# A one-core recommender tower: hot ids spread by TensorE, tables on two queues, zero products ahead, a second bank

## The chip, the cores and the metric

The kernel runs on 1 core of one Trainium2 chip. The metric is the device time of one execution in microseconds (us), the median of 3 runs.

## The reference

For 512 samples, 32 features look up a row of 64 numbers each in 32 tables of 1,000 to 125,000 rows. For each of the 496 pairs of features a 64 x 64 matrix stands between the two rows, and the product is one number per sample and pair. These 496 numbers and 16 dense ones pass through three small layers.

```python
e = jnp.stack([tbl_0[ids[:, 0]], tbl_1[ids[:, 1]], ..., tbl_31[ids[:, 31]]], axis=1)
kp = jnp.einsum('bpe,fpe,bpf->bp', p, kernel, q)      # p, q: rows of the pair's two features
h = jnp.concatenate([z, dense_ctx], axis=1)
h = jnp.maximum(h @ W_top1 + b_top1, 0.0)
h = jnp.maximum(h @ W_top2 + b_top2, 0.0)
y = h @ W_top3
```

Everything is in 32 bits: float32 data, int32 ids.

## The kernel before, in words

The 32 features are taken in 16 couples. The row of a feature stands turned, its 64 elements on 64 partitions and the samples along the free axis, so that `x_t[:, c, :]` (128 x 512) holds couple c. TensorE multiplies it with the pair matrices (`k_sb`, sixteen chunks of 512 KB that SP loads); VectorE multiplies the result with the other feature's rows; and TensorE (row steps, `prod`) or ScalarE and GpSimd (unit steps, `turned`) sum over the 64 elements. The order of these steps and of the couples' arrivals is written by hand in the string `WORK`: it begins with couples 0, 1, 2, three row steps (r), couples 3 and 4, one row step, couple 5, eight row steps, couple 6, seven row steps, couple 7. The work after that is mostly TensorE's, with VectorE close behind it.

**Thirteen couples (2, 4, 5, 6, ..., 15) are gathered.** SP loads `ids_sb` (L274), and GpSimd issues 104 indirect transfers (L246), eight to a couple, in that order. So couple 2 needs the gathers 1 to 8, couple 4 those up to 16, couple 5 those up to 24, and couple 6 those up to 32. The gathered rows are turned by four TensorE transposes into the PSUM bank `t_ps` (L452), and ScalarE copies that to `x_t` (L319).

**Three couples (0, 1 and 3: the "hot" ones, `HOT`, six tables of 1000 rows) are looked up by matmul.** The rows of a table lie over 125 partitions, 8 to a partition (`hot_table`, loaded by ScalarE's queue in a part of 112 and one of 13 partitions, L312). The ids of the two features of a couple lie on all 128 partitions, copied there from DRAM (`hot_ids`, SP, L277: three transfers of 512 KB). For each of 8 chunks VectorE compares them with the row number (L368, "match"), which gives a one-hot matrix in one of 8 slots of `k_sb`. TensorE multiplies the table chunk with it (L441, two half-width products that lie side by side, and two records each), adding up in `t_ps`. Every step of a look-up is so one match and one pair of products. A match whose slot is still in use waits for the product (`hot_used`). A look-up waits until ScalarE has copied the couple before out of `t_ps` (`wait_x`, L435).

**SP's queue.** It issues ids, hot ids 0 and 1, weight chunk 0, hot ids 2, and the chunks 1 to 7. Then it waits for all 24 look-up steps, since the one-hot slots lie where the chunks 8 to 15 belong (L290). Then it issues all the rest at once: eight chunks, dense rows and layer weights, some 6.3 MB. Below this is called the second burst. The gathers share the 16 DMA engines with it.

Of the kernel before, what the change touches and what calls it, by code (L numbers as in the profile page):

```python
# [5 lines left out]
I32 = mybir.dt.int32  # L6
# [19 lines left out]
HOT_ROWS = 1000  # L26
HOT_CHUNKS = 8
HOT_PARTS = HOT_ROWS // HOT_CHUNKS
HOT_SPRAYED = HOT_PARTS // 16 * 16
HOT_FEATURES = [n for n in range(FEATURES) if TABLE_ROWS[n] == HOT_ROWS][:2 * len(HOT)]  # L30
COLD_FEATURES = [n for n in range(FEATURES) if n not in HOT_FEATURES]
# [117 lines left out]
def build(nc, ids, ids_hot, tables, kpairs, dense_rows, w1, b1, w2, b2, w3, out):  # L149
    ctx = ExitStack()  # L150
    with ctx:
# [3 lines left out]
        def sem(name):  # L155
            return ctx.enter_context(nc.semaphore(name))
# [23 lines left out]


        early = late[:, :, :, :].rearrange("p a b n -> p (a b) n")
        hot_ids = early[:, 0:2 * len(HOT), :].bitcast(I32)
        hot_table = early[:, 2 * len(HOT):4 * len(HOT), :].rearrange("p f (c e) -> p f c e", e=EMB)
        k_flat = k_sb[:, :, :].rearrange("p q n -> p (q n)")
        one_hot = k_sb[:, HOT_AT:CHUNKS, :].rearrange("p s (f b) -> p s f b", f=2)

        h2_t = prod[:, 0, :, :]
        h1_t = prod[:, 1:3, :, :].rearrange("p a b n -> p (a b) n")
# [11 lines left out]
        pick_ready = sem("pick_ready")  # L201
        gathered = [sem(f"gathered{n}") for n in range(len(GATHERED))]
        rows_numbered = sem("rows_numbered")
        hot_ids_in = [sem(f"hot_ids_in{n}") for n in range(len(HOT))]
        hot_table_in = [sem(f"hot_table_in{n}") for n in range(len(HOT))]
        hot_made = sem("hot_made")
        hot_used = sem("hot_used")
# [19 lines left out]
        y_sum = sem("y_sum")  # L227
        y_ready = sem("y_ready")
        y_out = sem("y_out")

        block = ctx.enter_context(nc.Block())

# [39 lines left out]
        @block.sync  # L272
        def _(sp):
            sp.dma_start(ids_sb[:, :, :], ids).then_inc(ids_in, 16)  # L274

            def load_hot(n):
                sp.dma_start(hot_ids[:, 2 * n:2 * n + 2, :],  # L277
                             ids_hot[n:n + 1, :, :].broadcast_to([P, 2, BATCH])).then_inc(hot_ids_in[n], 16)

            def load_k(q):  # L280
                sp.dma_start(k_sb[:, q, :], kpairs[q, :, :]).then_inc(k_in[q], 16)

            load_hot(0)
            load_hot(1)
            load_k(0)
            load_hot(2)
            for q in range(1, HOT_AT):
                load_k(q)

            sp.wait_ge(hot_used, HOT_CHUNKS * len(HOT))  # L290
# [12 lines left out]
            sp.dma_start(out, y_sb[0:P:STRIP, :]).then_inc(y_out, 16)  # L303
            sp.wait_ge(y_out, 16)

        @block.scalar
        def _(act):
            for n in range(len(HOT)):
                for h in range(2):
                    rows = tables[2 * HOT[n] + h].rearrange("(p c) e -> p c e", c=HOT_CHUNKS)  # L310
                    for first, last in ((0, HOT_SPRAYED), (HOT_SPRAYED, HOT_PARTS)):
                        act.dma_start(hot_table[first:last, 2 * n + h, :, :],  # L312
                                      rows[first:last, :, :]).then_inc(hot_table_in[n], 16)
            def copy_x(c):
                if c in HOT:
                    act.wait_ge(hot_used, HOT_CHUNKS * (HOT.index(c) + 1))
                else:
                    act.wait_ge(x_made, GATHERED.index(c) + 1)
                nc.scalar.activation(x_t[:, c, :], t_ps[:, :], COPY).then_inc(x_ready, 1)  # L319

            def reduce(u):

                c, n, b = UNIT_STEPS[u]
                act.wait_ge(turned_done, u + 1)
                act.wait_ge(z_turned_zeroed, 1)
                for i in range(UNIT_PAIRS):
                    t, k = divmod(i, 2 * UNIT)
                    block, row = unit_row(c, n, i)
                    products = turned[:, u % TURNED_SLOTS, t, k * EMB:(k + 1) * EMB]
                    last = nc.scalar.activation(products, products, COPY,  # L330
                                                accum_out=z_turned[block - ROW_BLOCKS + 1][:, b, row:row + 1])
                last.then_inc(reduced[0], 1)

            for kind, i in ACT_ORDER:
                if kind == "copy":
                    copy_x(i)
                else:
                    reduce(i)
            act.wait_ge(z_rows_made, 1)
            nc.scalar.activation(z_t[:, ROW_BLOCKS, :], t_ps[:, :], COPY).then_inc(z_rows_copied, 1)  # L340
            act.wait_ge(weights_in, 16 * (2 * BLOCKS + 3))
            for n in range(H1T):
                act.wait_ge(h1_sum, n + 1)
# [10 lines left out]
        def _(dve):  # L354
            nc.vector.memset(ident[:, :], 0.0).then_inc(zeroed, 1)
            nc.vector.memset(pick[:, :], 0.0).then_inc(pick_zeroed, 1)
            dve.wait_ge(pick_zeroed, 1)
            nc.vector.memset(pick[0:EMB, STRIP - 2:STRIP - 1], 1.0)
            nc.vector.memset(pick[EMB:P, STRIP - 1:STRIP], 1.0).then_inc(pick_ready, 1)

            def match(n):

                dve.wait_ge(hot_ids_in[n], 16)
                for c in range(HOT_CHUNKS):
                    made = n * HOT_CHUNKS + c
                    if made >= HOT_SLOTS:
                        dve.wait_ge(hot_used, made - HOT_SLOTS + 1)
                    nc.vector.tensor_scalar(one_hot[0:HOT_PARTS, made % HOT_SLOTS, :, :],  # L368
                                            hot_ids[0:HOT_PARTS, 2 * n:2 * n + 2, :],
                                            hot_row[0:HOT_PARTS, c:c + 1], None, IS_EQUAL).then_inc(hot_made, 1)  # L370

# [52 lines left out]
        def _(pe):  # L424
# [7 lines left out]
            def look_up(c):  # L432
                n = HOT.index(c)
                pe.wait_ge(hot_table_in[n], 64)
                if c >= 1:  # L435
                    wait_x(c - 1)
                for q in range(HOT_CHUNKS):
                    made = n * HOT_CHUNKS + q
                    pe.wait_ge(hot_made, made + 1)
                    for h in range(2):  # L440
                        last = nc.tensor.matmul(  # L441
                            t_ps[h * EMB:(h + 1) * EMB, :], hot_table[0:HOT_PARTS, 2 * n + h, q, :],
                            one_hot[0:HOT_PARTS, made % HOT_SLOTS, h, :],
                            start=(q == 0), stop=(q == HOT_CHUNKS - 1), tile_position=(0, h * EMB))
                    last.then_inc(hot_used, 1)
# [29 lines left out]
            def contract(g):  # L475
                if g == FIRST_STEP[STEPS[g][0]]:
                    wait_x(STEPS[g][0])
                wait_slot(g)
                if IS_UNIT[g]:
                    c, n, b = STEPS[g]  # L480
                    at = UNIT_AT[c, n]
# [192 lines left out]
```

## Time and profile before

| | us |
|---|---|
| median of 3 runs (lowest, highest) | 237.88 (236.68, 238.33) |
| the profiled execution's own time | 237.81 |
| its span, first to last instruction | 236.0 |
| TensorE busy in the span | 216.8 (92%) |
| VectorE busy | 172.1 (73%) |
| GpSimd busy (gather issues and sums) | 150.9 (64%) |

All times in the rows below count from the span's start. The profiled execution lasted 1.8 us longer than its span. L441 stands for line 441 of the kernel. PEld is the loading of weights into TensorE, and a letter q behind an engine's name means its instruction queue. A float32 matmul leaves two records.

### The profile page before, as it was taken

How to read it: one execution, taken by the hardware profiler on the slowest of the kernel's cores; microseconds unless marked ns; L12 is line 12 of the kernel's file. 1: busy time of each engine (PE TensorE's matmuls, PEld its weight loads, DVE VectorE, ACT ScalarE, POOL GpSimd, SP SyncE). 2: the span in 40 equal slices, each digit the busy share in tenths (PEclk: the TensorE clock that was granted, in tenths of full speed). 3: DMA queues.
4: the chain of work that ended last, by engine and by line, in shares of the span. 5: the costliest groups of instructions: out<-in, count | busy, mean ns of one | idle time of the engine just before them, and what ended most of it. 6: DMA issues, size and time to landing. Idle time of an engine off the chain costs nothing.

```text
span 236.0 us, 3846 instructions
## 1 busy us (share of the span) xinstructions
PE 216.8 (92%) x1056; PEld 76.1 (32%) x1056; DVE 172.1 (73%) x168; ACT 137.1 (58%) x1073; POOL 150.9 (64%) x200
## 2 busy tenths in 40 slices
PE   0498898989997989989999999999999899999995
PEld 0133333323333333323333332322323233334441
DVE  0967751877876897898899889899898989841000
ACT  0201202001100899999999999999999999600122
POOL 3777777777777777777777720388988988600000
PEclk9999999999999999999999999999999999999999
DMA  6999414999211111111111100000000000000000
GB/s 204 324 314 358 139 31 136 351 363 359 45 24 28 29 27 26 29 27 27 28 28 27 27 18 0 1 4 0 1 0 0 4 1 1 0 3 0 0 0 0
DMA packets 9177, 17.62 MB, mean 75 GB/s; under 512 B 2770, under 2 KB 3414, under 8 KB 9156
## 3 DMA queue, kind: packets, MB, share of 16 engines
q1 hardware_dynamic: 4904, 12.43, 15.5%
q0 software_dynamic: 3328, 3.41, 6.7%
q10 hardware_dynamic: 924, 1.54, 2.1%
q8 instruction: 8, 0.13, 0.2%
q14 instruction: 13, 0.11, 0.1%
HBM read 17.37 MB, written 0.00 MB: 74 GB/s over the span
## 4 chain that ended last, share of the span: by engine, by line
PE 68%; POOL 14%; issue 8%; DVE 4%; DMA 4%; ACT 0%; DVEq 0%
PE bil L497 25%; PE bil L486 17%; PE z_ps L512 14%; POOL x_rows L246 14%; PE bil L544 4%; PE bil L573 3%; DMA x_rows<-tbl_dram,ids_sb 3%; DVE prod L393 2%; PE t_ps L452 2%; PE bil L566 1%; DMA ids_sb<-ids_dram 1%; DVE turned L383 1%; DVE x_t L398 1%; PE z_ps L559 0%; ACT prod L348 0%
## 5 line engine op out<-in xcount | busy, mean ns | idle before, releaser
L330 ACT ACTIVATE turned<-turned 128x64 f32<-128x64 f32 x528 | 125.9, 239 | 14.3 <-DVE turned L383 14.3
L246 POOL DMA_INDIRECT x_rows<-tbl_dram,ids_sb x104 | 102.1, 982 | 34.0 <-issue 31.4
L393 DVE TENSOR_TENSOR prod<-bil,x_t 128x1024 f32<-128x1024 f32 x80 | 94.2, 1214 | 19.6 <-PE bil L497 19.6
L330 ACT ACTIVATION_READ_ACCUMULATOR turned<-turned 128x1 f32 x528 | 98.1, 186 | 0.0
L497 PE MATMUL bil<-x_t,k_sb 64*128 64x512 f32 x320 | 81.4, 614 | 1.3 <-DVE prod L393 1.2
L383 DVE TENSOR_TENSOR turned<-bil,x_rows 128x1024 f32<-128x1024 f32 x48 | 57.0, 1215 | 6.7 <-PE bil L486 6.6
L261 POOL TENSOR_TENSOR turned<-turned 128x512 f32<-128x512 f32 (+4 forms) x75 | 45.5, 607 | 18.0 <-DVE turned L383 13.3
L486 PE MATMUL bil<-k_sb,x_t 64*128 64x512 f32 x192 | 50.3, 619 | 2.4 <-DVE x_t L398 2.4
L497 PEld LDWEIGHTS bil<-x_t,k_sb 64*128 64x128 f32 x320 | 27.6, 185 | 46.9 <-issue 19.7
L512 PE MATMUL z_ps<-prod,pick 128*32 128x512 f32 x320 | 38.5, 598 | 0.0
L319 ACT ACTIVATE x_t<-t_ps 128x512 f32<-128x512 f32 x8 | 4.8, 598 | 50.7 <-PE t_ps L441 27.8
L441 PE MATMUL t_ps<-k_sb,late 125*64 125x512 f32 x96 | 23.8, 654 | 10.1 <-DMA late<-tbl_dram 9.4
L486 PEld LDWEIGHTS bil<-k_sb,x_t 64*128 64x128 f32 x192 | 16.2, 185 | 30.8 <-DVE turned L383 13.8
L368 DVE TENSOR_SCALAR k_sb<-late,hot_row 125x1024 f32<-125x1024 int32 x24 | 17.4, 750 | 9.0 <-DMA late<-ids_hot_dram 5.0
L512 PEld LDWEIGHTS z_ps<-prod,pick 128*32 128x32 f32 x320 | 8.4, 109 | 27.1 <-issue 22.6
L441 PEld LDWEIGHTS t_ps<-k_sb,late 125*64 125x64 f32 x96 | 8.0, 150 | 25.0 <-issue 21.7
L344 ACT ACTIVATE prod<-bil,b_sb 128x512 f32<-128x512 f32 x4 | 2.7, 687 | 19.3 <-PE bil L566 19.2
L452 PE MATMUL t_ps<-ident,x_rows 128*128 128x128 f32 x52 | 8.5, 286 | 2.5 <-ACT x_t L319 1.6
L544 PE MATMUL bil<-late 128*128 128x512 f32 x24 | 10.7, 597 | 0.0
L452 PEld LDWEIGHTS t_ps<-ident,x_rows 128*128 128x128 f32 x52 | 5.4, 140 | 13.0 <-issue 10.4
L403 DVE TENSOR_TENSOR late<-z_ps,late 128x512 f32<-128x512 f32 x3 | 2.0, 683 | 8.1 <-PE z_ps L559 8.1
L573 PE MATMUL bil<-prod,w_sb 128*128 128x512 f32 x16 | 7.0, 592 | 0.0
(28 smaller groups left out, 30.9 us busy)
## 6 DMA issues: line engine op xcount, KB each, us to landing
k_sb<-kpairs_dram SPq DMA_DIRECT2D x16, 512.0 KB, 11.9
x_rows<-tbl_dram,ids_sb POOLq DMA_INDIRECT x104, 2.4
late<-ids_hot_dram SPq DMA_DIRECT2D x3, 512.0 KB, 7.2
late<-tbl_dram ACTq DMA_DIRECT2D x6, 224.0 KB
late<-w_dram SPq DMA_DIRECT2D x4, 256.0 KB
late<-dense_rows_dram SPq DMA_DIRECT2D x3, 256.0 KB, 5.2
w_sb<-w_dram SPq DMA_DIRECT2D x4, 128.0 KB
late<-tbl_dram ACTq DMA_DIRECT2D x6, 26.0 KB
```

Of the source, the lines that this page charges most:

```text
L246: nc.gpsimd.indirect_dma_start(x_rows[:, c, n, half * EMB:(half + 1) * EMB], None, tables[2 * k + half], bass.IndirectOffsetOnAxis(ap=ids_ ...
L261: nc.gpsimd.tensor_tensor(products[:, :, 0:half], products[:, :, 0:half], products[:, :, half:2 * half], ADD).then_inc(halved, 1)
L330: last = nc.scalar.activation(products, products, COPY, accum_out=z_turned[block - ROW_BLOCKS + 1][:, b, row:row + 1])
L368: nc.vector.tensor_scalar(one_hot[0:HOT_PARTS, made % HOT_SLOTS, :, :], hot_ids[0:HOT_PARTS, 2 * n:2 * n + 2, :], hot_row[0:HOT_PARTS, c:c ...
L383: nc.vector.tensor_tensor(turned[:, k % TURNED_SLOTS, :, :], bil[:, g % BIL_SLOTS, :, :], x, MULT).then_inc(turned_done, 1)
L393: nc.vector.tensor_tensor(prod[:, k % PROD_SLOTS, :, :], bil[:, g % BIL_SLOTS, :, :], x, MULT).then_inc(prod_done, 1)
L441: last = nc.tensor.matmul(t_ps[h * EMB:(h + 1) * EMB, :], hot_table[0:HOT_PARTS, 2 * n + h, q, :], one_hot[0:HOT_PARTS, made % HOT_SLOTS, ...
L452: last = nc.tensor.transpose(t_ps[:, b * P:(b + 1) * P], x_rows[:, b, n, :], ident[:, :])
L486: last = nc.tensor.matmul(bil[:, g % BIL_SLOTS, t, :], x_t[rows, c, b * P:(b + 1) * P], k_flat[rows, at * P:(at + UNIT) * P], start=True, ...
L497: last = nc.tensor.matmul(bil[:, g % BIL_SLOTS, t, :], k_flat[rows, at * P:(at + 1) * P], x_t[rows, moving, :], start=True, stop=True, til ...
L512: last = nc.tensor.matmul(z_ps[strip * STRIP:(strip + 1) * STRIP, :], pick[:, STRIP - 2 - 2 * s:2 * STRIP - 2 - 2 * s], prod[:, k % PROD_S ...
L544: nc.tensor.matmul(bil[:, n // 2, n % 2, :], w1_sb[:, g, n * P:(n + 1) * P], z_t[:, g, :], start=(g == 0), stop=False)
```

## The change

- The ids of the six hot features come in one transfer of 4 partitions x 1024 numbers (16 KB), the first that ScalarE issues, into a part of `prod` that is still free. (Eight columns, of which the last two repeat the first.)
- VectorE converts them, six times one partition x 512, from int32 to float32 (CAST).
- TensorE multiplies each row with a column of ones: six products with one contraction row and 125 output partitions, into the `bil` banks, in the row groups 0, 32, 64, 96, 0, 32 of the array. ScalarE copies the three pairs to `hot_ids` (125 x 1024 float32 each), which VectorE's matches then read and wait for.
- Of the six tables only table 1 stays on ScalarE's queue. SP issues table 0, 2 and 3 ahead of weight chunk 0, and 4 and 5 behind it.
- TensorE first multiplies zeros with zeros, two products with 256 columns each (`WARM_UPS`), in a part of `x_t` that VectorE clears first.
- Couple 1 is looked up into the bank `z_ps` (`bank_of`) and waits no longer for the copy of couple 0. Couple 3 waits as before.

```diff
+QUADS = 4
+WARM_UPS = 2
+WARM_COLUMNS = 256
...
-            load_hot(0)
-            load_hot(1)
+            load_table(0)
+            load_table(2)
+            load_table(3)
             load_k(0)
-            load_hot(2)
+            load_table(4)
+            load_table(5)
             for q in range(1, HOT_AT):
                 load_k(q)
...
         def _(act):
+            act.dma_start(quad_ids[0:P:P // QUADS, :, :], ids_hot).then_inc(quad_ids_in, 16)
+            rows = hot_rows(1)
+            for first, last in ((0, HOT_SPRAYED), (HOT_SPRAYED, HOT_PARTS)):
+                act.dma_start(hot_table[first:last, 1, :, :], rows[first:last, :, :]).then_inc(hot_table_in[0], 16)
+
             for n in range(len(HOT)):
...
+                act.wait_ge(hot_ids_spread, n + 1)
+                nc.scalar.activation(hot_ids[0:HOT_PARTS, 2 * n:2 * n + 2, :], bil[0:HOT_PARTS, n, :, :],
+                                     COPY).then_inc(hot_ids_ready, 1)
+
...
+            dve.wait_ge(quad_ids_in, 16)
+            for f in range(2 * len(HOT)):
+                row = slice(f % QUADS * (P // QUADS), f % QUADS * (P // QUADS) + 1)
+                nc.vector.tensor_copy(quad_ids_f[row, f // QUADS, :],
+                                      quad_ids[row, f // QUADS, :]).then_inc(quad_ids_cast, 1)
+
             def match(n):
 
-                dve.wait_ge(hot_ids_in[n], 16)
+                dve.wait_ge(hot_ids_ready, n + 1)
...
             def look_up(c):
                 n = HOT.index(c)
                 pe.wait_ge(hot_table_in[n], 64)
-                if c >= 1:
+                if c >= 2:
                     wait_x(c - 1)
...
-                            t_ps[h * EMB:(h + 1) * EMB, :], hot_table[0:HOT_PARTS, 2 * n + h, q, :],
+                            bank_of(c)[h * EMB:(h + 1) * EMB, :], hot_table[0:HOT_PARTS, 2 * n + h, q, :],
...
+            pe.wait_ge(zeros_ready, 1)
+            for _ in range(WARM_UPS):
+                nc.tensor.matmul(z_ps[:, 0:WARM_COLUMNS], zeros[:, 0:P], zeros, start=True, stop=True)
+
+            pe.wait_ge(ones_ready, 1)
+            for f in range(2 * len(HOT)):
+                at = f % QUADS * (P // QUADS)
+                pe.wait_ge(quad_ids_cast, f + 1)
+                last = nc.tensor.matmul(bil[0:HOT_PARTS, f // 2, f % 2, :], ones[at:at + 1, 0:HOT_PARTS],
+                                        quad_ids_f[at:at + 1, f // QUADS, :], start=True, stop=True,
+                                        tile_position=(at, 0))
+                if f % 2:
+                    last.then_inc(hot_ids_spread, 1)
```

TensorE's row at the start of the program, before (L441 are the look-ups, L452 the transposes of a gathered couple, L497 row steps; x32 are the look-ups of couples 0 and 1 together):

```order
L441 MATMUL t_ps<-k_sb,late 64x512 x32
L452 MATMUL t_ps<-ident,x_rows 128x128 x4
L497 MATMUL bil<-x_t,k_sb 128x512 x6
L441 MATMUL t_ps<-k_sb,late 64x512 x16
L452 MATMUL t_ps<-ident,x_rows 128x128 x4
```

And now (L571 zeros, L577 the spread ids, L480 look-ups, L491 transposes, L539 row steps):

```order
L571 MATMUL z_ps<-x_t 128x256 x2
L577 MATMUL bil<-prod 125x512 x6
L480 MATMUL t_ps<-k_sb,late 64x512 x16
L480 MATMUL z_ps<-k_sb,late 64x512 x16
L491 MATMUL t_ps<-ident,x_rows 128x128 x4
L539 MATMUL bil<-x_t,k_sb 128x512 x6
L480 MATMUL t_ps<-k_sb,late 64x512 x16
L491 MATMUL t_ps<-ident,x_rows 128x128 x4
```

Eight products stand ahead of the look-ups, and the second look-up writes another bank; the rest keeps its order.

SP's row up to the wait for the look-ups, before:

```order
L274 DMA ids_sb<-ids_dram 128x128
L277 DMA late<-ids_hot_dram 128x1024 x2
L281 DMA k_sb<-kpairs_dram 128x1024
L277 DMA late<-ids_hot_dram 128x1024
L281 DMA k_sb<-kpairs_dram 128x1024 x8
```

And now (L302 tables, L306 weight chunks; the last of the eight waits for the look-ups, before and now):

```order
L297 DMA ids_sb<-ids_dram 128x128
L302 DMA late<-tbl_dram 112x512
L302 DMA late<-tbl_dram 13x512
L302 DMA late<-tbl_dram 112x512
L302 DMA late<-tbl_dram 13x512
L302 DMA late<-tbl_dram 112x512
L302 DMA late<-tbl_dram 13x512
L306 DMA k_sb<-kpairs_dram 128x1024
L302 DMA late<-tbl_dram 112x512
L302 DMA late<-tbl_dram 13x512
L302 DMA late<-tbl_dram 112x512
L302 DMA late<-tbl_dram 13x512
L306 DMA k_sb<-kpairs_dram 128x1024 x8
```

Ten transfers of tables have taken the place of three of ids.

## Rows read from the trace of the kernel before

**Rows 1.** The page: busy time, and tenths of 40 slices of the span (5.9 us each).

```profile
PE 216.8 (92%) x1056; PEld 76.1 (32%) x1056; DVE 172.1 (73%) x168; ACT 137.1 (58%) x1073; POOL 150.9 (64%) x200
...
PEclk9999999999999999999999999999999999999999
DMA  6999414999211111111111100000000000000000
```

**Rows 2.** Waits of TensorE: for whom, us in total, times, longest.

```profile
PE t_ps L441 <- DMA late<-tbl_dram: 9.4, 1, 9.4
...
PE t_ps L452 <- DMA x_rows<-tbl_dram,ids_sb: 0.9, 1, 0.9
```

**Rows 3.** The chain that ended last, its first 60 us: start, us, what.

```profile
0.74 3.19 DMA ids_sb<-ids_dram
...
20.27 0.94 POOL x_rows L246
...
36.84 0.94 POOL x_rows L246
...
38.09 0.94 POOL x_rows L246
...
46.84 6.15 DMA x_rows<-tbl_dram,ids_sb
```

**Rows 4.** Timeline of TensorE: start, us, line, operation, records [idle before].

```profile
9.39 9.66 PE L441 MATMUL t_ps<-k_sb,late 125*64 125x512 f32 x32 [9.39 <-DMA late<-tbl_dram]
...
19.79 7.09 PE L441 MATMUL t_ps<-k_sb,late 125*64 125x512 f32 x32 [0.73 <-issue]
...
39.42 1.13 PE L497 MATMUL bil<-x_t,k_sb 64*128 64x512 f32 x4
40.48 0.66 PE L452 MATMUL t_ps<-ident,x_rows 128*128 128x128 f32 x4
...
50.19 1.92 PE L512 MATMUL z_ps<-prod,pick 128*32 128x512 f32 x16
53.03 0.66 PE L452 MATMUL t_ps<-ident,x_rows 128*128 128x128 f32 x4 [0.92 <-DMA x_rows<-tbl_dram,ids_sb]
```

**Rows 5.** Line 441, 9 to 14.5 us: records, ns min/median/max.

```profile
L441 PE MATMUL t_ps<-k_sb,late x12: 1044/1059/1116, 9.4 to 13.7; 125*64 125x512 f32 x12
```

**Rows 6.** Line 441, 15 to 19 us, likewise.

```profile
L441 PE MATMUL t_ps<-k_sb,late x20: 592/592/634, 14.5 to 18.5; 125*64 125x512 f32 x20
```

**Rows 7.** Timeline of VectorE: the matches.

```profile
6.29 6.08 DVE L368 TENSOR_SCALAR k_sb<-late,hot_row 125x1024 f32<-125x1024 int32 x9 [5.00 <-DMA late<-ids_hot_dram]
...
14.80 5.04 DVE L368 TENSOR_SCALAR k_sb<-late,hot_row 125x1024 f32<-125x1024 int32 x6 [0.94 <-PE t_ps L441]
20.97 6.69 DVE L368 TENSOR_SCALAR k_sb<-late,hot_row 125x1024 f32<-125x1024 int32 x8 [1.13 <-PE t_ps L441]
```

**Rows 8.** Timeline of GpSimd: gathers 1, 4, 5, 10 and 11.

```profile
4.21 1.09 POOL L246 DMA_INDIRECT x_rows<-tbl_dram,ids_sb  x1 [2.58 <-DMA ids_sb<-ids_dram]
...
8.18 1.02 POOL L246 DMA_INDIRECT x_rows<-tbl_dram,ids_sb  x1 [0.30 <-issue]
9.50 1.02 POOL L246 DMA_INDIRECT x_rows<-tbl_dram,ids_sb  x1 [0.30 <-issue]
...
16.83 1.41 POOL L246 DMA_INDIRECT x_rows<-tbl_dram,ids_sb  x1 [0.30 <-issue]
18.55 1.41 POOL L246 DMA_INDIRECT x_rows<-tbl_dram,ids_sb  x1 [0.30 <-issue]
```

**Rows 9.** Timeline of SP's queue: the first transfer of the second burst.

```profile
38.11 0.33 SPq L281 DMA_DIRECT2D k_sb<-kpairs_dram  x1
```

**Rows 10.** Gathers (line 246) issued at 36.5 to 38 us.

```profile
DMA to landing us min/median/max: 2.3/2.4/2.4
```

**Rows 11.** Gathers (line 246) issued at 9 to 14 us.

```profile
DMA to landing us min/median/max: 6.4/6.7/6.9
```

**Rows 12.** Groups by line and shape: copies by ScalarE.

```profile
L319 ACT ACTIVATE x_t<-t_ps 128x512 f32<-128x512 f32 x8 | 4.8, 598 | 50.7 <-PE t_ps L441 27.8 <-PE t_ps L452 22.9
```

More of the change, by code:

```diff
@@ L182, in build @@
         early = late[:, :, :, :].rearrange("p a b n -> p (a b) n")
-        hot_ids = early[:, 0:2 * len(HOT), :].bitcast(I32)
+        hot_ids = early[:, 0:2 * len(HOT), :]
         hot_table = early[:, 2 * len(HOT):4 * len(HOT), :].rearrange("p f (c e) -> p f c e", e=EMB)
@@ L186, in build @@
         one_hot = k_sb[:, HOT_AT:CHUNKS, :].rearrange("p s (f b) -> p s f b", f=2)
+        quad_ids = prod[:, 0, :, :].bitcast(I32)
+        quad_ids_f = prod[:, 1, :, :]
+        ones = prod[:, 2, 0, 0:P]
+        zeros = x_t[:, COUPLES - 1, 0:WARM_COLUMNS]
         h2_t = prod[:, 0, :, :]
@@ L203, in build @@
         rows_numbered = sem("rows_numbered")
-        hot_ids_in = [sem(f"hot_ids_in{n}") for n in range(len(HOT))]
+        quad_ids_in = sem("quad_ids_in")
+        zeros_ready = sem("zeros_ready")
+        ones_ready = sem("ones_ready")
+        quad_ids_cast = sem("quad_ids_cast")
+        hot_ids_spread = sem("hot_ids_spread")
+        hot_ids_ready = sem("hot_ids_ready")
         hot_table_in = [sem(f"hot_table_in{n}") for n in range(len(HOT))]
@@ L229, in build, with hot_rows, bank_of @@
         y_out = sem("y_out")
+        def hot_rows(f):
+            return tables[2 * HOT[f // 2] + f % 2].rearrange("(p c) e -> p c e", c=HOT_CHUNKS)
+        def bank_of(c):
+            return z_ps[:, :] if c == HOT[1] else t_ps[:, :]
         block = ctx.enter_context(nc.Block())
@@ L274, in _, with load_table @@
             sp.dma_start(ids_sb[:, :, :], ids).then_inc(ids_in, 16)
-            def load_hot(n):
-                sp.dma_start(hot_ids[:, 2 * n:2 * n + 2, :],
-                             ids_hot[n:n + 1, :, :].broadcast_to([P, 2, BATCH])).then_inc(hot_ids_in[n], 16)
+            def load_table(f):
+                rows = hot_rows(f)
+                for first, last in ((0, HOT_SPRAYED), (HOT_SPRAYED, HOT_PARTS)):
+                    sp.dma_start(hot_table[first:last, f, :, :],
+                                 rows[first:last, :, :]).then_inc(hot_table_in[f // 2], 16)
             def load_k(q):
                 sp.dma_start(k_sb[:, q, :], kpairs[q, :, :]).then_inc(k_in[q], 16)
-            load_hot(0)
-            load_hot(1)
+            load_table(0)
+            load_table(2)
+            load_table(3)
             load_k(0)
-            load_hot(2)
+            load_table(4)
+            load_table(5)
             for q in range(1, HOT_AT):
@@ L307, in _ @@
         def _(act):
+            act.dma_start(quad_ids[0:P:P // QUADS, :, :], ids_hot).then_inc(quad_ids_in, 16)
+            rows = hot_rows(1)
+            for first, last in ((0, HOT_SPRAYED), (HOT_SPRAYED, HOT_PARTS)):
+                act.dma_start(hot_table[first:last, 1, :, :], rows[first:last, :, :]).then_inc(hot_table_in[0], 16)
             for n in range(len(HOT)):
[L309 to L313, printed above, removed]
+                act.wait_ge(hot_ids_spread, n + 1)
+                nc.scalar.activation(hot_ids[0:HOT_PARTS, 2 * n:2 * n + 2, :], bil[0:HOT_PARTS, n, :, :],
+                                     COPY).then_inc(hot_ids_ready, 1)
             def copy_x(c):
@@ L318, in copy_x @@
                     act.wait_ge(x_made, GATHERED.index(c) + 1)
-                nc.scalar.activation(x_t[:, c, :], t_ps[:, :], COPY).then_inc(x_ready, 1)
+                nc.scalar.activation(x_t[:, c, :], bank_of(c), COPY).then_inc(x_ready, 1)
             def reduce(u):
@@ L354, in _ @@
         def _(dve):
+            nc.vector.memset(zeros, 0.0).then_inc(zeros_ready, 1)
             nc.vector.memset(ident[:, :], 0.0).then_inc(zeroed, 1)
+            nc.vector.memset(ones, 1.0).then_inc(ones_ready, 1)
             nc.vector.memset(pick[:, :], 0.0).then_inc(pick_zeroed, 1)
@@ L478, in contract @@
                 wait_slot(g)
+                if g == 0:
+                    pe.wait_ge(hot_ids_ready, len(HOT))
                 if IS_UNIT[g]:
@@ L651 @@
         "ids": ids.reshape(BTILES, P, FEATURES).transpose(1, 0, 2),
-        "ids_hot": ids[:, hot_columns].T.reshape(len(HOT), 2, BATCH),
+        "ids_hot": ids[:, hot_columns + hot_columns[:-len(hot_columns) % QUADS]].T.reshape(
+            -1, QUADS, BATCH).transpose(1, 0, 2),
         **{f"tbl_{n}": np.asarray(inputs[f"tbl_{n}"]) for n in range(FEATURES)},
```

## The prediction, made before the changed kernel ran

> **What bounds the kernel now.** Read the page first [rows 1]: TensorE is busy 216.8 of 236.0 us, and from the sixth slice on it is nearly full. So the change, which touches only the start, is worth what it moves the point at which TensorE's unbroken work begins, if nothing else holds that point. Then the waits of TensorE [rows 2]: 9.4 us until the first hot tables are in, and a single wait for a gather, 0.9 us. Then the chain [rows 3]. It doesn't run through the look-ups. It goes from the ids (0.74 us, landed 3.19 later) through GpSimd's gather issues one after the other, up to gather 32 at 46.84, its landing 6.15 us later, and the transposes of couple 6 at 53.03 [rows 4]; from there it is TensorE's. So two lines run side by side up to 53 us: TensorE's own (tables, three look-ups, rows), which arrives 0.9 us before the other, and the gathers. Whatever brings TensorE forward by more than 0.9 us has to bring the gathers forward too, or it becomes waiting.
>
> Couple 5 needs gather 24. Before, that was issued at 36.84 [rows 3] and landed 2.4 later [rows 10], at 39.2, and TensorE came to it at 40.48 [rows 4]: 1.2 us of slack. From there TensorE worked through to 52.11 (50.19 and 1.92) without a pause: 11.6 us. These two numbers, when gather 24 lands and 11.6, make the new time.
>
> **What paces the gathers.** The gather issues are 1.25 us apart (36.84 to 38.09) [rows 3]. From gather 4 to 5, with VectorE's matches back to back (9 in 6.08 us, one each 0.67), it is 1.32; from 10 to 11 it is 1.72 [rows 8], with matches that wait for TensorE and come 0.86 apart (6 in 5.04 us) [rows 7]. In both cases a gather spans two matches: 2 x 0.67 and 2 x 0.86. Gather 12 at 20.27 falls in VectorE's pause before 20.97 and takes 0.94 again, while the transfers are as dense as before (slices of 9) [rows 1]. So the matches delay the gathers, not the traffic. Altogether 23 issues from gather 1 to 24 took 36.84 - 4.21 = 32.6 us where 23 x 1.25 = 28.8 would do: 3.9 us lost. The Trainium skill ("GPSIMD Engine Reference", Specifications) says that GpSimd shares its SBUF interfaces with VectorE and contends with VectorE's instructions in a 2-port mode; the trace agrees by these cadences.
>
> **The change, part by part.**
>
> Ids: 1.5 MB of copied ids leave the queues. The small transfer is issued at about 0.74. Its landing isn't in the trace: 2.3 at least (the fastest gather) [rows 10], 3.2 at most (the ids) [rows 3]; I take 2.6, so 3.3. Six casts of 1 x 512: nearest is half a match, 0.34 each (bound: a whole one, 0.67). The second is done at 4.1. The spread products are at the slow level at first. A look-up step of two side-by-side products took 7.09/8 = 0.89 at the fast level, twice that is 1.7. If the products of different row groups run side by side, the first pair is done at 5.9; if not, at 7.6; I take the first, since look-up pairs do. ScalarE's copy of 512 elements takes 598 ns [rows 12]; for 1024 that bounds it by 0.6 and 1.2, and I take 1.0, since most of it should grow with the elements. First match: 7.1 (7.1 to 9.5), against 6.29. This part alone is 0.8 us later.
>
> Tables: before, the first four table transfers shared the queues with 1.5 MB of ids and weight chunk 0. Now about 0.9 MB stands ahead of or beside tables 0 and 1. They can't set the start before the first one-hot matrix, at 7.9, unless they land after it (bounds: 3.9, when the ids ahead of them landed, and 9.4 as before); I take 7.9. TensorE starts 1.5 us earlier.
>
> Zeros: two products of 256 columns, about 1.7 us of TensorE in its wait, which cost nothing. The records of the first look-up took 1059 ns [rows 5] until 14.5 us and 592 after [rows 6]: the 1.2 and the 2.4 GHz level, though the page prints a full clock throughout. At the slow level the first look-up pair took 9.66 us where the second took 7.09 [rows 4] (one look-up is 8 steps of two products, 32 records). So 2.6 us is all that an early fast clock can give. Zeros and spread products run from 1.2 to 8 us with one gap; I take a third of the loss as left, 0.9 (bounds 0 and 2.6).
>
> Second bank: the step from the first look-up to the second was 19.79 - 19.05 = 0.7 us; it goes.
>
> Sum on TensorE's line: start 7.9; two look-ups 7.1 + 0.9 + 7.0 = 15.0, so 22.9. Before, the second ended at 26.88, and 11.2 us later, at 38.11, SP began the second burst [rows 9]. That stretch (couple 2, three rows, the third look-up) keeps its length: the burst now begins at 34.1, and TensorE is ready for couple 5 at 36.5 (40.48 - 38.11 = 2.4 later). That line is 4.0 us earlier.
>
> Sum on the gathers' line: with one-hot slots for 8 steps and TensorE starting 0.8 us behind VectorE, the 24 matches hardly wait. Match i (from 0) can begin at 0.67 i, and its slot is free at 0.8 + 0.86 (i - 7), which is the earlier of the two up to i = 27; with 0.9 us of slow clock in the first steps, up to i = 22. So they run through in 16 us. So 12 gathers lose 0.07 each, 0.9, and I add 0.7 for casts and the last matches: 1.6 instead of 3.9. Gather 24 is issued at 4.21 + 28.8 + 1.6 = 34.6, which is 2.3 earlier. But that is 0.5 us into the second burst, not 1.3 before it. The landing is then between 2.4 [rows 10] and 6.15 (gather 32, 8.7 us into the burst; another full stretch had 6.7 [rows 11]). Requests of the burst have yet to pile up; I take 5.0, nearer to the loaded row. Landed at 39.6, couple 5 begins at 39.7, 0.8 earlier. Then 11.6 us: 51.3. Gather 32, issued 10 us after gather 24, lands at 44.6 + 6.15 = 50.8: not late. So couple 6 comes at 51.3 instead of 53.03: 1.7 us, of which 0.9 is the wait removed. Of TensorE's 4.0 us the rest becomes a wait of 3 us before couple 5.
>
> Behind couple 6 nothing changes; no gather was waited for there, and they are all earlier. The profiled execution took 237.81 (median of the runs 237.88): **forecast 236.1.**
>
> **Rivals.**
>
> (a) *The clock falls in the new wait.* Between the row step before couple 5 (at 39.42 before [rows 4]) and the rows behind its transposes TensorE has nothing but the transposes for some 4 us. The trace of before shows no such pause behind the first look-up; its pauses are of 0.7 and 0.9 us [rows 4]. If the clock drops to the 1.2 GHz level there, the rows behind it pay what the first look-up paid, 2.6 us (9.66 against 7.09): 236.1 + 2.6 = 238.7. For it: the pause is new. Against it: it may be just too short, and with a later burst shorter still. The Trainium skill ("TensorE: Matmul & The Clock Gate", Why this matters for your kernels) says that pauses between bursts of matmuls put the clock back to half rate; no stretch here shows it inside the program.
>
> (b) *The earlier burst hits the gathers (slower).* If the matches slow the gathers as before (they wait for slots, or float input changes their pace), gather 24 stays at 36.84, but now 2.7 us inside the burst, and lands after 6.15 instead of 2.4: 43.0 instead of 39.2. Couple 5 then begins at 43.1, couple 6 at 54.7, 1.7 us later than before: 239.5. TensorE's pause grows to 6.6 us, and with the fall of the clock it is 242.1; I put the case at 240.8. It decides for a loss once gather 24 lands after 53.0 - 11.6 - 0.1 = 41.3, that is, once it is issued inside the burst and after 41.3 - 6.15 = 35.2. Against it: the cadence of 1.32 [rows 8] with matches back to back.
>
> (c) *More comes through.* Gather 24 misses the burst (landing 2.4 to 3.5) and the clock stays up: couple 5 at 37.5 to 38, couple 6 as gather 32 lets it, near 50: 234.8.
>
> (d) *It does not do what it says.* The ids' long way (transfer, cast, product, copy) or row groups that don't overlap start the look-ups at 9.4 or later, with the clock as slow as before: the burst begins about 1 us before the old time, and couple 6 0 to 0.9 us: 237.5.
>
> **Chances.** Forecast 0.48 (own range 235.2 to 237.0), (a) 0.24, (b) 0.10, (c) 0.10, (d) 0.08. About 1%, 2.4 us, is what a measurement of this kernel can tell from no change. Faster by over 1% means under 235.5: (c) and a little more than a third of the forecast, as its landing bound is wide: 0.10 + 0.18 = 0.28. Slower by over 1% means over 240.2: most of (b) and the tail of (a): 0.09. The rest is 0.63. The range reaches from (c) to past (a): 234.4 to 239.2.
>
> **What would show it.** Right: first product of a look-up near 7.9 us, second look-up with no pause before it, matches 0.67 apart through all 24, gather issues 1.32 apart up to 23 us, gather 24 at 34 to 35, SP's burst near 34, a wait of TensorE for a gather before couple 5, couple 6's transposes near 51.3, and the same 183 us from there. The forecast is wrong if gather 24 is issued after 35.5, if rows behind couple 5 show records over 1000 ns, or if couple 5 doesn't wait at all.

## The result, and the profile after

The changed kernel took 235.93 us (median of 14 runs, 234.86 to 236.76) against 237.93 (14 runs): a ratio of 0.9917, with a 95% interval of 0.9901 to 0.9933, so 2.0 us faster. The forecast was 236.1. The profiled execution took 236.08 us, its span 234.3 (before: 237.81 and 236.0).

The waits of TensorE after the change (for whom, us in total, times, longest), against [rows 2]:

```profile
PE z_ps L571 <- DVE x_t L386: 1.2, 1, 1.2
PE t_ps L491 <- DMA x_rows<-tbl_dram,ids_sb: 0.9, 1, 0.9
PE bil L577 <- DVE prod L397: 0.5, 1, 0.5
...
PE t_ps L480 <- DVE k_sb L407: 0.3, 1, 0.3
```

The 9.4 us for the tables are gone. The wait for a gather is still one, and still 0.9 us. Where it stands is shown by TensorE's timeline of the changed kernel, against [rows 4] (L480 look-ups, L491 transposes, L539 rows, L554 sums):

```profile
1.19 2.08 PE L571 MATMUL z_ps<-x_t 128*128 128x256 f32 x4 [1.19 <-DVE x_t L386]
3.74 4.67 PE L577 MATMUL bil<-prod 1*125 1x512 f32 x12 [0.47 <-DVE prod L397]
8.69 9.45 PE L480 MATMUL t_ps<-k_sb,late 125*64 125x512 f32 x32 [0.28 <-DVE k_sb L407]
17.96 7.05 PE L480 MATMUL z_ps<-k_sb,late 125*64 125x512 f32 x32
...
38.61 0.66 PE L491 MATMUL t_ps<-ident,x_rows 128*128 128x128 f32 x4
...
48.32 1.92 PE L554 MATMUL z_ps<-prod,pick 128*32 128x512 f32 x16
51.18 0.66 PE L491 MATMUL t_ps<-ident,x_rows 128*128 128x128 f32 x4 [0.94 <-DMA x_rows<-tbl_dram,ids_sb]
```

Couple 5's transposes (38.61) have no wait ahead of them, couple 6's (51.18) have the same 0.94 as before. Couple 6 begins 1.85 us earlier, and the span ends 1.7 earlier. The first look-up still takes 9.45 us (before 9.66); the second follows it at once. It begins only 0.7 us earlier than before (8.69 against 9.39), and what it waits for now is its first one-hot matrix.

The other line, in the changed kernel's chain of its first 60 us, against [rows 3]:

```profile
0.74 1.94 DMA ids_sb<-ids_dram
...
14.96 1.02 POOL x_rows L269
...
19.36 1.41 POOL x_rows L269
...
34.96 0.94 POOL x_rows L269
...
44.96 6.17 DMA x_rows<-tbl_dram,ids_sb
```

The ids landed after 1.94 us instead of 3.19, which alone moves all gathers 1.25 us forward. Gather 24 was issued at 34.96 (before 36.84), gather 32 at 44.96, landing 6.17 later, as before. The cadence of 1.41 us issues with their 0.30 between is still there. VectorE's matches in the changed kernel show why, against [rows 7]:

```profile
7.55 11.38 DVE L407 TENSOR_SCALAR k_sb<-late,hot_row 125x1024 f32<-125x1024 f32 x16 [1.27 <-ACT late L342]
19.11 6.69 DVE L407 TENSOR_SCALAR k_sb<-late,hot_row 125x1024 f32<-125x1024 f32 x8 [0.17 <-PE z_ps L480]
```

The last eight again come 0.86 apart, waiting for slots. SP's second burst begins at 36.24 instead of 38.11:

```profile
36.24 0.33 SPq L306 DMA_DIRECT2D k_sb<-kpairs_dram  x1
```

So TensorE's own line gained 1.87 us (38.61 against 40.48) and the gathers' line 1.88, by coincidence the same.

### The profile page after: what moved, and what is told of

Read it like the earlier page. It is cut to its first block, busy times and chain, and to the rows that moved or that the text cites. A ratio compares the mean times of both kernels' runs of the same rounds, so it can differ in the third digit from the quotient of the medians.

```text
span 234.3 us, 3888 instructions
## 1 busy us (share of the span) xinstructions
PE 223.2 (95%) x1072; PEld 80.1 (34%) x1072; DVE 175.4 (75%) x176; ACT 140.1 (60%) x1076; POOL 150.1 (64%) x200
## 4 chain that ended last, share of the span: by engine, by line
PE 69%; POOL 14%; issue 8%; DVE 4%; DMA 3%; ACT 0%; DVEq 0%
PE bil L539 25%; PE bil L528 17%; PE z_ps L554 14%; POOL x_rows L269 14%; PE bil L600 4%; PE bil L629 3%; DMA x_rows<-tbl_dram,ids_sb 3%; DVE prod L432 2%; PE t_ps L491 2%; PE bil L622 1%; DVE turned L422 1%; DMA ids_sb<-ids_dram 1%; DVE x_t L437 1%; PE z_ps L615 0%; ACT prod L379 0%
## 5 line engine op out<-in xcount | busy, mean ns | idle before, releaser
L539 PE MATMUL bil<-x_t,k_sb 64*128 64x512 f32 x320 | 81.5, 615 | 1.3 <-DVE prod L432 1.2
L539 PEld LDWEIGHTS bil<-x_t,k_sb 64*128 64x128 f32 x320 | 27.7, 186 | 46.9 <-issue 19.5
L554 PE MATMUL z_ps<-prod,pick 128*32 128x512 f32 x320 | 38.5, 598 | 0.0
L350 ACT ACTIVATE x_t<-t_ps 128x512 f32<-128x512 f32 x7 | 4.2, 597 | 40.9 <-PE t_ps L491 23.0
L407 DVE TENSOR_SCALAR k_sb<-late,hot_row 125x1024 f32<-125x1024 f32 x24 | 17.2, 757 | 2.3 <-ACT late L342 1.3
L554 PEld LDWEIGHTS z_ps<-prod,pick 128*32 128x32 f32 x320 | 8.4, 109 | 27.1 <-issue 22.6
L480 PE MATMUL t_ps<-k_sb,late 125*64 125x512 f32 x64 | 16.5, 676 | 0.3 <-DVE k_sb L407 0.3
L491 PE MATMUL t_ps<-ident,x_rows 128*128 128x128 f32 x52 | 8.5, 286 | 2.5 <-ACT x_t L350 1.6
L491 PEld LDWEIGHTS t_ps<-ident,x_rows 128*128 128x128 f32 x52 | 5.4, 140 | 13.1 <-issue 10.4
L480 PEld LDWEIGHTS t_ps<-k_sb,late 125*64 125x64 f32 x64 | 5.3, 156 | 12.1 <-issue 9.8
L480 PE MATMUL z_ps<-k_sb,late 125*64 125x512 f32 x32 | 7.0, 592 | 0.0
```

What stands on the lines that cost most here:

```text
L480: last = nc.tensor.matmul(bank_of(c)[h * EMB:(h + 1) * EMB, :], hot_table[0:HOT_PARTS, 2 * n + h, q, :], one_hot[0:HOT_PARTS, made % HOT_S ...
L491: last = nc.tensor.transpose(t_ps[:, b * P:(b + 1) * P], x_rows[:, b, n, :], ident[:, :])
L539: last = nc.tensor.matmul(bil[:, g % BIL_SLOTS, t, :], k_flat[rows, at * P:(at + 1) * P], x_t[rows, moving, :], start=True, stop=True, til ...
L554: last = nc.tensor.matmul(z_ps[strip * STRIP:(strip + 1) * STRIP, :], pick[:, STRIP - 2 - 2 * s:2 * STRIP - 2 - 2 * s], prod[:, k % PROD_S ...
```

## The experiments

Ratios are to the kernel before, timed on the same chip beside each run; the changed kernel itself has 0.9917.

### Without the zeros, and with one bank

```diff
-WARM_UPS = 2
+WARM_UPS = 0
```

> The changed kernel without its two products of zeros. Theory G (couple 6 is held by the landing of gather 32, TensorE's own line has 0.9 us of slack): the first look-up ends 0 to 0.9 us later, couple 6 still begins near 51.2, time 235.9 +- 0.3. Rival Z (the zero products bring the clock up earlier and that is what was gained): the records over 1000 ns last longer, the first look-up takes over 10 us, the time rises by 0.5 to 1.5.

Measured: 235.98 us, ratio 0.9923 (0.9892 to 0.9953). Theory G holds: the zeros are worth nothing that can be told from noise. The first look-up of this kernel:

```profile
8.71 9.76 PE L480 MATMUL t_ps<-k_sb,late 125*64 125x512 f32 x32 [0.29 <-DVE k_sb L407]
```

Then the second bank is taken away, with the zeros kept:

```diff
-            return z_ps[:, :] if c == HOT[1] else t_ps[:, :]
+            return t_ps[:, :]
...
-                if c >= 2:
+                if c >= 1:
                     wait_x(c - 1)
```

> The changed kernel with couple 1 looked up into t_ps again, behind the copy of couple 0. Theory G: the second look-up begins 0.7 later, TensorE's wait for the gather of couple 6 shrinks from 0.9 to 0.2, time unchanged within 0.3. Rival B (the second bank is a gain of its own): 0.7 us slower.

Measured: 236.52 us, ratio 0.9945 (0.9924 to 0.9965), 0.7 us above the changed kernel's ratio, though the intervals overlap. Neither expectation is met cleanly. The expected part is there: TensorE's wait before couple 6 fell to 0.5. But gather 24 came at 35.79, 0.8 later than in the changed kernel, and a second wait for a gather, of 0.5, stands before couple 7. Most of the 0.8 isn't the work of the edit, which can act only behind the first look-up, at 18 us: gather 5 was already 0.65 us late. Gather 5 in the changed kernel, then gathers 5 and 24 and the start of the second burst in this one:

```profile
8.33 1.02 POOL L269 DMA_INDIRECT x_rows<-tbl_dram,ids_sb  x1 [0.30 <-issue]
```
```profile
8.98 1.01 POOL L269 DMA_INDIRECT x_rows<-tbl_dram,ids_sb  x1 [0.32 <-issue]
...
35.79 0.94 POOL L269 DMA_INDIRECT x_rows<-tbl_dram,ids_sb  x1 [0.30 <-issue]
```
```profile
37.08 0.33 SPq L306 DMA_DIRECT2D k_sb<-kpairs_dram  x1
```

So one trace can't price the bank here; the run with the late burst below does it better.

### Twelve slots

```diff
-HOT_SLOTS = 8
+HOT_SLOTS = 12
...
-                elif q >= HOT_AT + BLOCKS:
+                elif HOT_AT + BLOCKS <= q < HOT_AT + 2 * BLOCKS:
```

> The changed kernel with 12 one-hot slots instead of 8 (four weight chunks move from the first stretch to the second burst). Theory M (matches that wait for slots pace the gathers): all 24 matches run 0.67 apart, the five gathers of 1.41 us take 1.02, gather 24 is issued near 33.0 instead of 34.96, gather 32 near 43.0; couple 6 is then bound by TensorE's line, 0.9 earlier, 235.0. Rival T (traffic of the transfers slows the gather issues): gather issues keep 1.41 or change with the traffic that ends earlier, not with the matches.

Measured: 234.94 us, ratio 0.9888 (0.9858 to 0.9918). VectorE's timeline of this kernel, then GpSimd's with the issue of gather 24:

```profile
7.53 16.22 DVE L407 TENSOR_SCALAR k_sb<-late,hot_row 125x1024 f32<-125x1024 f32 x24 [1.27 <-ACT late L342]
```
```profile
32.95 0.94 POOL L269 DMA_INDIRECT x_rows<-tbl_dram,ids_sb  x1 [0.30 <-issue]
```

All 24 matches ran 0.67 apart, and gather 24 came at 32.95: theory M, to 0.05 us. The edit also moves four weight chunks, so the traffic of the first stretch changes with it; the next experiment tests the matches alone. Couple 6 began at 49.15 without a wait, 2.0 us earlier than in the changed kernel: 0.9 is the wait, and most of the rest is a first look-up that took 8.45 instead of 9.45 us in this execution, which the edit doesn't explain. The median fell by 1.0 as expected (by 0.7 if the ratios are compared, whose intervals overlap). A new wait of 0.9 us stands before couple 7: the burst, now longer, still slows the gathers' landings.

### The match-like instructions added where the queues rest

```diff
+                if g == 2:
+                    ...
+                    for flat, columns, count in ((prod_flat, 1024, 4), (turned_flat, 1408, 3)):
+                        for n in range(count):
+                            nc.vector.tensor_scalar(flat[0:HOT_PARTS, n * columns:(n + 1) * columns],
+                                                    x_flat[0:HOT_PARTS, 0:columns],
+                                                    hot_row[0:HOT_PARTS, 0:1], None, IS_EQUAL).then_inc(extra, 1)
+                    dve.wait_ge(extra, 7)
```

> The changed kernel with seven match-like instructions more in VectorE's pause before couple 3's rows (31 to 37 us), where the transfers are at rest: four of 125 x 1024, then three of 125 x 1408, back to back, results unused. Theory M (a gather spans two matches): gathers beside the first four are 1.32 apart, beside the three longer ones about 1.7 to 1.8 (two of some 0.86 each), and 1.25 before and after. Rival T (traffic slows the gathers): 1.25 throughout.

VectorE, then GpSimd, in this kernel's timeline:

```profile
31.14 2.73 DVE L465 TENSOR_SCALAR prod<-x_t,hot_row 125x1024 f32<-125x1024 f32 x4
33.79 2.67 DVE L465 TENSOR_SCALAR turned<-x_t,hot_row 125x1408 f32<-125x1408 f32 x3
```
```profile
30.18 0.94 POOL L270 DMA_INDIRECT x_rows<-tbl_dram,ids_sb  x1 [0.30 <-issue]
31.43 1.27 POOL L270 DMA_INDIRECT x_rows<-tbl_dram,ids_sb  x1 [0.30 <-issue]
33.00 1.02 POOL L270 DMA_INDIRECT x_rows<-tbl_dram,ids_sb  x1 [0.31 <-issue]
34.33 1.39 POOL L270 DMA_INDIRECT x_rows<-tbl_dram,ids_sb  x1 [0.30 <-issue]
36.02 1.26 POOL L270 DMA_INDIRECT x_rows<-tbl_dram,ids_sb  x1 [0.30 <-issue]
37.58 0.94 POOL L270 DMA_INDIRECT x_rows<-tbl_dram,ids_sb  x1 [0.31 <-issue]
```

The traffic meanwhile, in the windows from 31 to 34 and from 34 to 36.4 us (busy us and counts of TensorE, weight loads, VectorE, ScalarE, GpSimd; the last three numbers are granted clock, DMA share, GB/s):

```profile
31.00:34.00 3.00, 3.00 (x16) 1.00 (x14) 3.00 (x6) 0.00 (x0) 2.39 (x3) 1.00 0.12 22
34.00:36.40 2.40, 2.40 (x12) 0.57 (x8) 2.40 (x3) 0.00 (x0) 1.79 (x3) 1.00 0.09 14
```

From 33.00 to 34.33, beside the short instructions, the issues are 1.33 apart; from 34.33 to 36.02, beside the long ones, 1.69; before and behind them 1.25. The DMA engines are 9 to 12% busy there, so the instructions of VectorE do it, and not the traffic: theory M. The intervals at the two edges, from 31.43 and from 36.02, are 1.57 and 1.56; the theory doesn't give these sizes, and the first is longer than the 1.32 expected.

The one timed execution of this kernel took 238.75, a microsecond more than the kernel before (237.75, also one execution), and for a reason that had been rival (b) and (a). Gather 24 was issued at 36.02 instead of 34.96, only 0.4 us ahead of the burst, and its issue lasted 1.26 us. The burst, and TensorE around couple 5:

```profile
36.46 0.33 SPq L307 DMA_DIRECT2D k_sb<-kpairs_dram  x1
```
```profile
40.75 0.73 PE L502 MATMUL t_ps<-ident,x_rows 128*128 128x128 f32 x4 [1.85 <-DMA x_rows<-tbl_dram,ids_sb]
41.41 5.28 PE L550 MATMUL bil<-x_t,k_sb 64*128 64x512 f32 x16
```

It landed 4.7 us after its issue; TensorE waited, and the 16 records behind couple 5 took 5.28 instead of 3.70. Three more windows of this kernel say why:

```profile
38.00:41.00 3.00, 1.15 (x6) 0.32 (x5) 1.22 (x1) 0.47 (x1) 2.39 (x3) 1.00 1.01 361
41.20:44.60 3.40, 3.40 (x10) 1.52 (x10) 1.06 (x1) 0.60 (x1) 2.67 (x3) 0.50 0.96 350
44.70:48.00 3.30, 3.30 (x26) 0.99 (x22) 3.04 (x4) 0.00 (x0) 2.39 (x4) 1.00 1.02 376
```

The granted clock was 0.50, the 1.2 GHz level, right behind the pause, and cost 1.6 us.

### One gather more in front

```diff
+            nc.gpsimd.indirect_dma_start(
+                turned[:, 0, 0, 0:EMB], None, tables[2 * GATHERED[0]],
+                bass.IndirectOffsetOnAxis(ap=ids_sb[:, 0, 2 * GATHERED[0]:2 * GATHERED[0] + 1], axis=0),
+            ).then_inc(gathered[0], 16)
```

> The changed kernel with one more gather in front of all others (its rows unused), which moves every gather 1.25 us back, about as much as the earlier landing of the ids had moved them forward. Theory G (couple 6 is held by gather 32, one for one): gather 32 issued near 46.2, couple 6 at 52.4, 1.2 us slower than the changed kernel, ratio to before 0.997. Rival L (the gain came from TensorE's own earlier start): at most the 0.9 us by which TensorE's line was ahead is lost, or nothing; ratio 0.992.

Measured: 238.51 us (12 runs, 235.89 to 241.84), ratio 0.9987 (0.9958 to 1.0016; the two longest are left out of it). These numbers mix two kinds of execution. Five took 235.89 to 237.46 us (median 236.62) at a mean granted clock of 0.998 or more, and seven 238.42 to 241.84 (median 238.91) at 0.993 or less. In ratios to the kernel before (237.78) the five lost 0.8 us to the changed kernel, less than the 1.2 expected of theory G and as much as rival L allows, and the seven 3.1. The profiled one (239.0) is of the second kind. It shows that the gathers' line binds, but by gather 24 and couple 5, not by gather 32 and couple 6 as expected. Its chain, timeline of TensorE and one window:

```profile
35.72 5.20 DMA x_rows<-tbl_dram,ids_sb
```
```profile
40.96 0.66 PE L495 MATMUL t_ps<-ident,x_rows 128*128 128x128 f32 x4 [3.47 <-DMA x_rows<-tbl_dram,ids_sb]
41.55 5.40 PE L543 MATMUL bil<-x_t,k_sb 64*128 64x512 f32 x16
```
```profile
42.50:45.70 3.20, 3.20 (x10) 1.37 (x8) 2.36 (x2) 0.00 (x0) 2.29 (x3) 0.50 1.03 398
```

Gather 24 was issued at 35.72, 0.7 us behind the start of the burst (35.05), and landed 5.2 later; TensorE waited 3.5, the clock fell, and couple 6 began at 54.22. The Trainium skill ("TensorE: Matmul & The Clock Gate", Why this matters for your kernels) says that pauses between bursts of matmuls, if they are long enough, bring the clock back to half rate; this run and the one above agree, with 0.50 granted behind pauses of 3.5 and 1.9 us. Behind the waits of 0.9 us in the kernel before and in the changed one no record is slow.

### The second burst held back

```diff
             sp.wait_ge(hot_used, HOT_CHUNKS * len(HOT))
+            sp.wait_ge(gathered[GATHERED.index(9)], 16 * 2 * BTILES)
```

> The changed kernel with SP's second burst held until the gathers of couple 9 are in. Theory G: gather 32 lands about 2.4 us after its issue at 44.96 instead of 6.2, so no wait of TensorE before couple 6, which begins at 50.2: 235.0. Rival (the landing isn't what holds couple 6, or the burst behind couple 9 then holds a later couple): 235.9 or more, with a wait for a gather near 80 us.

Measured: 234.08 us, ratio 0.9860 (0.9824 to 0.9895). TensorE of this kernel:

```profile
8.06 8.46 PE L481 MATMUL t_ps<-k_sb,late 125*64 125x512 f32 x32 [0.25 <-DVE k_sb L408]
...
48.56 0.66 PE L492 MATMUL t_ps<-ident,x_rows 128*128 128x128 f32 x4
```

No wait for a gather is left anywhere; the chunks come in time. By the ratios the gain over the changed kernel is 1.4 us, with intervals that don't overlap, where 0.9 was expected. The profiled execution (233.33, the shortest of the six) began couple 6 2.6 us earlier: 0.9 is the wait, 0.6 an earlier start of the look-ups and 1.0 a first look-up of 8.46 instead of 9.45 us. The last two differ from execution to execution, since the edit touches nothing before 34 us; with the gathers out of the way all of them reaches couple 6, where it would have ended in the wait before.

The same line in the kernel before, alone:

```diff
             sp.wait_ge(hot_used, HOT_CHUNKS * len(HOT))
+            sp.wait_ge(gathered[GATHERED.index(9)], 16 * 2 * BTILES)
             for q in range(HOT_AT, CHUNKS):
```

> The kernel before, with SP's second burst held until the gathers of couple 9 are in, and nothing else. Theory G (gather 32's slow landing in the burst held couple 6): it lands 2.4 instead of 6.2 us after its issue at 46.84, TensorE doesn't wait for it, couple 6 begins at 52.1 instead of 53.0: 0.9 faster than before, ratio 0.996. Rival (the burst matters more than by that one wait, or not at all): ratio 0.99 or less, or 1.0.

Measured: 237.57 us, ratio 0.9988 (0.9967 to 1.0009): nothing to be told from no change, and the expected 0.996 lies just outside the interval. The wait went as theory G has it (gather 32 landed after 2.4 us, and couple 6 didn't wait), but couple 6 began at 52.83, since TensorE's own line was late here: its tables came only at 11.37 us (9.39 in [rows 4]).

```profile
11.37 8.47 PE L442 MATMUL t_ps<-k_sb,late 125*64 125x512 f32 x32 [11.37 <-DMA late<-tbl_dram]
```

The edit can't have delayed the tables. So in these two executions the kernel before was held by one line and then by the other, close together; that this is why the median didn't move is argued from the two traces and not shown.

Three more are the changed kernel with the late burst under them. The first uses one bank:

```diff
             sp.wait_ge(hot_used, HOT_CHUNKS * len(HOT))
+            sp.wait_ge(gathered[GATHERED.index(9)], 16 * 2 * BTILES)
...
-            return z_ps[:, :] if c == HOT[1] else t_ps[:, :]
+            return t_ps[:, :]
...
-                if c >= 2:
+                if c >= 1:
                     wait_x(c - 1)
```

> The changed kernel with the second burst held (as in the run with the late burst, 234.1) and couple 1 in t_ps again. Theory G: with no gather waited for, TensorE's line binds, and the pause of 0.7 us between the first two look-ups now costs its full length: 234.8. Rival (a second bank is worth nothing in any case): 234.1.

Measured: 235.13 us, ratio 0.9885 (0.9858 to 0.9912), 0.6 us or more above the three other kernels with the late burst, though the intervals overlap. This is theory G: the pause stands in the trace and no gather is waited for, so the bank is worth about its 0.7 us where TensorE's line binds.

```profile
18.24 7.09 PE L481 MATMUL t_ps<-k_sb,late 125*64 125x512 f32 x32 [0.73 <-issue]
```

The second leaves the zeros out:

```diff
-WARM_UPS = 2
+WARM_UPS = 0
...
             sp.wait_ge(hot_used, HOT_CHUNKS * len(HOT))
+            sp.wait_ge(gathered[GATHERED.index(9)], 16 * 2 * BTILES)
```

> The changed kernel with the second burst held and without the two products of zeros. If the zero products bring the clock up earlier, TensorE's line, which binds now, loses up to 1.5: 235 or more. Theory N (they don't; the rise of the clock comes some us after the first look-up begins, with or without them): 234.1 +- 0.4.

Measured: 233.92 us, ratio 0.9841 (0.9814 to 0.9868): theory N. Without zeros, and with TensorE's line binding, nothing is lost. Its first look-up took 9.01 us; in the eight traces of kernels with zeros it took 8.45 to 10.02.

The third has twelve slots, and waits for couple 8's gathers:

```diff
-HOT_SLOTS = 8
+HOT_SLOTS = 12
...
             sp.wait_ge(hot_used, HOT_CHUNKS * len(HOT))
+            sp.wait_ge(gathered[GATHERED.index(8)], 16 * 2 * BTILES)
...
-                elif q >= HOT_AT + BLOCKS:
+                elif HOT_AT + BLOCKS <= q < HOT_AT + 2 * BLOCKS:
```

> The changed kernel with 12 one-hot slots and the second burst held until the gathers of couple 8 are in. Both measures free the gathers' line, which no longer binds after the first of them. Theory G: the same as with the late burst alone, 234.1 +- 0.3. Rival (each has a gain of its own): 233.3 or less.

Measured: 234.58 us, ratio 0.9854 (0.9833 to 0.9876), by the ratio the same as with the late burst alone (0.9860), though the time itself is 0.2 us past what was expected: theory G. Where the gathers are ahead anyway, faster gathers bring nothing.

### Why the ids came earlier

Two edits of the kernel before: ScalarE's table transfers behind a wait for the ids, or SP's copied ids behind it.

```diff
         def _(act):
+            act.wait_ge(ids_in, 16)
             for n in range(len(HOT)):
```

> The kernel before, with ScalarE's twelve table transfers held until the ids are in. Theory A (the tables' transfers on the other queue delay the ids' landing): ids land 1.9 to 2.1 after their issue instead of 3.2, the first gather begins near 3.0. Rival S (the copied ids behind them on SP's own queue do): 3.2, 4.2.

```diff
+            sp.wait_ge(ids_in, 16)
             load_hot(0)
             load_hot(1)
```

> The kernel before, with SP's copied hot ids and all behind them held until the ids are in. Theory A: the ids still land 3.2 after their issue. Rival S: 1.9 to 2.1, the first gather near 3.0.

The ids' transfer in the first and in the second (issue to landing):

```profile
DMA to landing us min/median/max: 1.8/1.8/1.8
```
```profile
DMA to landing us min/median/max: 2.7/2.7/2.7
```

Before it was 3.2, and 2.9 in the run above that changes only the second burst of the kernel before. So the tables on ScalarE's queue account for 1.1 to 1.4 us of the ids' landing. The 0.2 to 0.5 of the copied ids can't be told from the 0.3 by which these two executions differ. Theory A has the larger part; one execution of each was taken. Both kernels are slower (240.35 and 239.95), as their look-ups start at 14.11 and 12.96.

The experiments leave two parts of the change untested alone: the ids spread by TensorE, and the tables on two queues.

## Why the prediction was right, point by point

**What bounds the kernel.** Right: two lines up to couple 6, then TensorE's unbroken work. The gain at couple 6 (1.85) came out as the gain of the span (1.7).

**The sizes on TensorE's line were too good.** It gained 1.9 us, not 4.0. Two terms were mis-sized. The first is the start, 8.69 and not 7.9. ScalarE's first copy began at 6.42 instead of 5.9, since the first pair of spread products needed 2.7 us, from 3.74 to that copy, where 1.7 was taken; and from the first match (7.55) to the first product it was 1.1 us and not 0.8. The copies:

```profile
6.42 3.05 ACT L342 ACTIVATE late<-bil 125x1024 f32<-125x1024 f32 x3 [2.38 <-PE bil L577]
```

The second is the clock. The term "a third of the loss as left, 0.9" was 2.4: the first look-up took 9.45 against 7.05. The zeros show no effect on it: the clock came up some us into the first look-up with or without them. The 0.7 of the second bank was right: the second look-up has no pause before it.

**The cadence of the gathers: mechanism right, size off.** Two matches to a gather was shown by the twelve slots (gather 24 at 32.95, 33.0 expected) and by the added instructions. But since the clock stayed slow, TensorE did fall 8 slots behind: the last eight matches waited. Of the 2.3 us expected from this, 0.6 came. The Trainium skill ("GPSIMD Engine Reference", Specifications) has GpSimd's SBUF interfaces shared with VectorE and contended for by some of VectorE's instructions; both experiments agree.

**A term that was missing.** The ids' landing was taken as unchanged. It came 1.25 us earlier. That and the 0.6 make the 1.9 us of the gathers' line.

**The wait moved otherwise, and the number was right by luck.** A wait of 3 us before couple 5 was forecast, behind a burst from 34.1. Since the burst came at 36.24 and gather 24 at 34.96, it landed after 2.4 instead of 5.0, and nothing waited for couple 5. "If couple 5 doesn't wait at all" was named as a sign that the forecast is wrong, and it is met. Of the signs of being right, the start of the look-ups, the cadence through all 24 matches, the start of the burst and the wait before couple 5 failed too. Couple 5 began at 38.61, 1.1 us earlier than the 39.7 of the sum; gather 32, put down as "not late", landed at 51.13 and held couple 6 for 0.94. These two errors cancel, and so the sum (51.3, against 51.18) is right. Gather 24 itself came near the 34.6 of the sum by two more errors that cancel: 1.25 us of the ids left out, 1.7 too much expected of the matches.

**The rivals.** What happened is nearest to (c): gather 24 missed the burst, the clock stayed up, and couple 6 came as gather 32 let it. Only the time was that of the forecast, as gather 32 let it come at 51.2 and not near 50. (a) and (b) did not happen in the changed kernel, but they are real: one gather more brings both, near the prices named (a pause of 3.5 us, where some 4 was taken; a landing of 5.2, where the sum has 5.0 and (b) 6.15; 1.7 us by the clock, where 2.6 was taken). The point from which (b) decides, gather 24 issued inside the burst and after 35.2, was worked out for a burst from 34.1 and can't be carried over. What counts in the runs is the distance to the burst. Issued 1.3 us ahead of it, gather 24 landed after 2.4 to 2.5 us, also in the kernel with one bank, where that was at 35.79. Issued 0.4 ahead of it (36.02) it took 4.7, and 0.7 behind its start 5.2. The changed kernel has these 1.3 us as its margin. Of (d) only the slow clock came true.

**The version that beats both.** The changed kernel with the second burst held back, without zeros: 0.9841 (0.9814 to 0.9868). No gather up to couple 9's meets the burst there, so the loss of the run with one gather more should not be possible in it. That, and whether its spread over many executions is smaller, was not tested.

## What to carry to other kernels

Where two lines run up to the same point, size both, and give the gain as the smaller of the two; then ask what the faster line releases earlier (here the second burst) and whom it hits. Transfers that aren't needed for long can be held back by a wait on the work that is needed first: one such line was worth 1.4 us in the changed kernel. In the kernel before it was worth nothing that can be told from noise, although the wait that it aimed at went. Products of zeros to bring up the clock have to be checked by the durations of the records behind them.

## What the runs showed of the hardware that was not expected

- Six one-row products in separate row groups took 4.67 us of TensorE, 0.78 each. A look-up's product took 0.86 at the 1.2 GHz level (six of them, twelve records, begin from 8.7 to 13.0). The six had no visible part in raising the clock: in the changed kernel the records of the first look-up stayed at 1061 ns (median of twelve) up to 13 us and were 592 from there, although TensorE had been busy nearly all the time since 1.2 us. The profile prints a granted clock of 1.00 for both stretches.

```profile
L480 PE MATMUL t_ps<-k_sb,late x12: 831/1061/1117, 8.7 to 13.0; 125*64 125x512 f32 x12
```

- The landing of one 64 KB transfer, the first of its queue, went from 3.2 (2.9 in another execution) to 1.8 us when another queue's larger transfers were held until it was in.
- In the changed kernel gather 24, issued 1.3 us ahead of the second burst, landed after 2.4 us, and the next eight, issued from its start on, after 4.3 to 6.2.
- The issues of gathers on GpSimd are as far apart as two tensor-scalar instructions of VectorE that run beside them take, from 1.33 to 1.72 us, with the DMA engines at 0.1 as at 1.0 of their time. Where such instructions begin or end beside an issue, it was 1.56 and 1.57.
